# First layer of a two-layer block: where ScalarE takes the last exponents of a chunk, and sixteen blocks written out instead of a loop over pairs

## The chip, the cores and the metric

One core of a Trainium2 chip. The time is the device time of one execution in microseconds (us); lower is better. The engines are TensorE (PE; its weight loads are shown apart as PEld), VectorE (DVE), ScalarE (ACT), GpSimd (POOL) and SyncE (SP), which here only issues DMAs.

## The reference, cut to what matters

Layer 0 is a state-space layer (Mamba 2 style) on 8 images of 1024 tokens and 512 channels; layer 1 is an attention and a mixture of experts. The change lies in layer 0 alone, which computes:

```
zxbcdt = einsum('blc,dc->bld', layernorm(groupnorm(x)), in_proj_w)
z, xBC, dt = split(zxbcdt)                  # 1024, 1152, 16 columns
xBC = silu(causal_conv4(xBC) + b)           # xh, B, C
dt = softplus(dt + dt_bias); A = -exp(A_log)
h[t] = h[t-1]*exp(dt*A) + dt*xh (x) B       # scan over 1024 tokens, 16 heads
y = h.C + D*xh;  y = rmsnorm(y * silu(z)) * rms_w
x = x + relu(batchnorm(conv2d_1x1(y @ out_proj_w.T)))
```

## The kernel before, in words

`first_layer` works through 16 blocks of 512 tokens (t = 0 to 15, two for each image, p = t modulo 2), and each block in 4 chunks of 128 tokens. A block has three kinds of work: **A**, the front half for the block t+1 (layer norm `n0..n3`, transposes and split `b0..b3`, the projection for dt, and the nine column groups `x0..x8` with their convolution); **z**, the eight gate projections `z0..z7` of the block t; and the chunked scan itself, **B**, whose output stage **O** for the chunk c-1 runs inside the chunk c.

Each engine walks through its own hand-written order, and all synchronization is by counting semaphores (`Count`, whose `wait` is line 55). A string such as `ACT_ORDER` gives the steps of one chunk; a step `F1..F5` is a gap that a table (`ACT_FILL` and the like) fills with A and z units, by chunk. So moving a name in a string moves instructions on one engine only. The steps that matter here are:

- `a0..a3` (B): a decay matrix for four heads each. TensorE multiplies (line 674), ScalarE applies a Relu (801) and an Exp (803) and writes `es`, VectorE masks `es` (970), and TensorE uses it in `d0..d3` (645).
- `Ores` (O, VectorE): two operations on the output of the previous chunk (993 and 996, into `xres`); the second frees that chunk's PSUM bank.
- `st` (B): TensorE's state update (691); `sa` (975) adds it on VectorE.
- `z` units: TensorE's 12 matmuls (596 to 598), ScalarE's Tanh (785), VectorE's product (939).
- `n` units: TensorE's transposes (609), VectorE's statistics (861, 864), GpSimd's four small operations (516 to 521), ScalarE's scaling into `tn` (732).
- `x` units: TensorE's projection, ScalarE's copies `raw` and `cv` (774, 779), VectorE's three taps (932), ScalarE's Tanh (724, step `h`), VectorE's product (833).
- `e0`, `e1` (659), `xa`, `xb` (664), `gb` (668), `yo` (683): the start of a chunk on TensorE. `e0` is its first step. The longest VectorE operation of a chunk is `ce` (958), for which `yo` waits.

TensorE's results go through a ring of 6 PSUM banks (`psR`), handed out in the order of `PE_ORDER`; the matmul that takes a bank waits (`free`) until the user of six units before has read it. In chunk 0 that makes `z3` follow `n0`, `st` follow the output of the chunk before (freed by `Ores`), `z5` follow `a3`, `z6` follow `z3`, `z7` follow `n2`.

The chunk's order on TensorE is `... a2 Oss Oout d1 a3 F3 d2 st F4 d3 F5`, and on VectorE `... a2 F2 Orv a3 Ores F3 sa F4`. On every engine the block 0 is written out, then a hardware loop (line 420) runs 7 times over a pair of blocks (1+2, 3+4, ..., 13+14), and the block 15 is written out. Inside the loop the semaphore thresholds depend on the loop's counter, so the waits compare against a register (`L55 REGISTER_ALU` rows in the order below); outside it they are constants.

Of the kernel before, what the change touches and what calls it, by code (L numbers as in the profile page):

```python
# [16 lines left out]
NB, C, L = 8, 512, 1024  # L17
# [45 lines left out]
def first_layer(nc, io, consts, keep, debug=None):  # L63

    ctx = ExitStack()
    with ctx:
        def sb(name, shape, dt=F32):
            return ctx.enter_context(nc.sbuf_tensor(name, shape, dt))

        def sem(name):  # L70
            return ctx.enter_context(nc.semaphore(name))
# [15 lines left out]
        bd = sb("bd", [P, NZ, P])  # L87
# [11 lines left out]
        with ExitStack() as c0:  # L99
# [23 lines left out]
            with nc.Block() as block:  # L123
# [83 lines left out]
                def _(v):  # L207
# [93 lines left out]
                   (1, "F2"): "b0 b1 b2 b3", (1, "F4"): "dt x0", (1, "F5"): "dT x1",  # L301
                   (2, "F1"): "x2", (2, "F2"): "x3", (2, "F3"): "cs x4", (2, "F4"): "x5", (2, "F5"): "x6",
                   (3, "F1"): "x7", (3, "F2"): "t3 x8"}
        ACT_ORDER = "e0 e1 a0 F0 Osq bd F1 a1 F2 a2 F3 a3 F4 F5".split()
        ACT_FILL = {(0, "F1"): "z0 z1", (0, "F2"): "z2", (0, "F3"): "n0 n1 z3 z4", (0, "F4"): "z5 n2 n3 z6", (0, "F5"): "z7",
# [13 lines left out]
        def fill(table, c, s):  # L319
            return table.get((c, s), "").split()  # L320
# [50 lines left out]
        act_names |= {f"x{d}": [f"raw{d}", f"cv{d}"] for d in range(ND)} | {f"h{d}": [f"th{d}"] for d in range(ND - 1)}  # L371
        actA = Count(sem("act_a"), sum((act_names.get(u, []) for u in flat(ACT_ORDER, ACT_FILL)), []))
        actP = Count(sem("act_p"), "abs e et0 et1 wend".split())
# [23 lines left out]
        def walk(engine, order, table, stage_a, stage_z, stage_b, stage_o, before=None):  # L397

            if before:
                before()  # L400
            for n in flat(order, table):
                stage_a(0, 0, n, PRO)

            def slot(t, p, mode):
                for c in range(CH):
                    for s in order:
                        if s[0] == "F":
                            for u in fill(table, c, s):
                                if u[0] == "z":
                                    stage_z(t, p, int(u[1:]), mode)  # L410
                                elif mode != LAST:
                                    stage_a(t + 1, 1 - p, u, mode)
                        elif s[0] != "O":
                            stage_b(t, p, s, c, mode)
                        elif c:
                            stage_o(t, p, s, c - 1, mode)
                        elif mode != FIRST:
                            stage_o(t - 1, 1 - p, s, CH - 1, mode)
            slot(0, 0, FIRST)
            with engine.Fori(0, NB - 1) as b:  # L420
                slot(b * 2 + 1, 1, STEADY)
                slot(b * 2 + 2, 0, STEADY)
            slot(NBLK - 1, 1, LAST)
            for s in order:
                if s[0] == "O":
                    stage_o(NBLK - 1, 1, s, CH - 1, END)
# [10 lines left out]
        with nc.Block() as block:  # L437
            @block.sync
            def _(sp):
# [55 lines left out]
                def stage_o(t, p, s, c, mode):  # L495
                    if s == "Ores":
                        dveO.wait(sp, t, f"o2_{c}")
                        sp.dma_start(t1[bass.ds(t * CH + c, 1)].rearrange("a p n -> p (a n)"), xres[:, c % 2]).then_inc(t1_out[c % 2], 16)

                walk(sp, SP_ORDER, SP_FILL, stage_a, stage_z, stage_b, stage_o, before)  # L500
                for i in range(2):
                    sp.wait_ge(t1_out[i], 16 * (NBLK * CH // 2 + 1))

            @block.gpsimd
            def _(pool):
# [33 lines left out]
                def stage_o(t, p, s, c, mode):  # L539
# [8 lines left out]
                    if s == "Or":  # L548
                        dveO.wait(pool, t, f"rv_{c}")
                        prev(dveO, pool, t, "o1", c)  # L550
                        poolO.inc(nc.gpsimd.tensor_tensor(rr[:, 1:2], rr[:, 0:1], nhalf[:, :], ALU.pow), f"r_{c}")

                walk(pool, POOL_ORDER, POOL_FILL, stage_a, lambda *a: None, stage_b, stage_o)

            @block.tensor
            def _(pe):
# [137 lines left out]
                def stage_o(t, p, s, c, mode):  # L694
# [12 lines left out]
                    peO.inc(mm, f"{s[1:]}_{c}")  # L707

                walk(pe, PE_ORDER, PE_FILL, stage_a, stage_z, stage_b, stage_o)

            @block.scalar
            def _(act):
# [109 lines left out]

                walk(act, ACT_ORDER, ACT_FILL, stage_a, stage_z, stage_b, stage_o)

# [1159 lines left out]
def program(nc, io):  # L1984
    ctx = ExitStack()
    with ctx:
        def sb(name, shape, dt=F32):
            return ctx.enter_context(nc.sbuf_tensor(name, shape, dt))
        consts = {k: sb("k_" + k, [P, P]) for k in _CONSTS1}
        first_layer(nc, io, consts, None)  # L1990
        consts["probs"] = sb("probs", [P, NT // 4])
        attention(nc, io, consts)
        keep = {"wur": sb("wur", [P, 2, FF]), "wuh": sb("wuh", [P, KC, FF], F32R), "wul": sb("wul", [P, KC, FF], F32R), "wdr": sb("wdr", [P, 4, 2, C]), "slot": sb("slot", [P, 2]),
                "rowi": sb("rowi", [P, 2 * E], I32), "blkf": sb("blkf", [P, E, 2])}
        keep["wu_in"] = [ctx.enter_context(nc.semaphore(f"wu_in{i}")) for i in range(2)]
        keep["wd_in"] = [ctx.enter_context(nc.semaphore(f"wd_in{i}")) for i in range(4)]
        routing(nc, io, consts, keep)
        experts(nc, io, consts, keep)
# [63 lines left out]
```

How the kernel before makes its waits and increments, by code:

```python
    def wait(self, engine, t, name, back=0):  # L54
        engine.wait_ge(self.sem, (t + (2 - back)) * self.n + self.at[name] + 1)
# [82 lines left out]
                @block.sync  # L138
                def _(sp):
                    with sp.Fori(0, NB // 2) as h:
                        for q in range(2):
                            sp.wait_ge(gx_used, 2 * h + q + 1)
                            sp.dma_start(gx[:, q], io["x_ch"][bass.ds(2 * h + q, 1)].rearrange("b (k p) n -> p (b k) n", p=P)).then_inc(gx_ins[q], 16)
                    sp.wait_ge(win_hi, 2)
                    sp.dma_start(wsplit[:, :, 0].rearrange("t p n -> p t n"), winh[:, :, :].bitcast(F32)).then_inc(ws_out, 16)
                    sp.wait_ge(win_lo, 1)
                    sp.dma_start(wsplit[:, :, 1].rearrange("t p n -> p t n"), win[:, :, :]).then_inc(ws_out, 16)
                    sp.wait_ge(ws_out, 32)
# [1 line left out]
                @block.gpsimd  # L150
                def _(pool):
                    for dst, src in loads:
                        pool.dma_start(dst, src).then_inc(w_in, 16)
                    nc.gpsimd.memset(nhalf[:, :], -0.5).then_inc(p_s, 1)
                    pool.wait_ge(p_s, 1)
                    nc.gpsimd.memset(csN[32:64, :, :], 1.0).then_inc(p_m, 1)
                    pool.wait_ge(p_m, 1)
                    nc.gpsimd.memset(bd[:, :, :], 0.0).then_inc(p_m, 1)
                    pool.wait_ge(p_m, 2)
                    pool.wait_ge(w_in, 16 * len(loads))
                    pool.wait_ge(p_s, 1)
```

## Time and profile before

| | us |
|---|---|
| median of 3 runs | 5074.79 (5074.06 to 5077.03) |
| the profiled execution, own time | 5077.55 |
| its span in the trace | 5075.7 |
| first layer, about | 35 to 2530 |
| PE busy over the span | 4196.8 (83%) |
| DVE busy | 2840.4 (56%) |
| ACT busy | 1699.1 (33%) |
| POOL busy | 927.1 (18%) |
| DMA, mean | 90 GB/s |

The busy shares are means over the whole kernel. The chain that ended last reaches back only a few us from the end, so the first layer has to be read from its own stretch: which engine is never idle for long there, and what ends its idle times.

### The profile page before, as it was taken

The numbers are of one execution on the slowest core, as the hardware profiler recorded it, in microseconds if no ns is written. First come the engines' busy times: TensorE is split into PE (matmuls) and PEld (weight loads), VectorE is DVE, ScalarE is ACT, GpSimd is POOL, SyncE is SP. The second block draws the span as 40 slices with busy tenths as digits, with TensorE's granted clock in tenths as the row PEclk, the third lists the DMA queues.
The fourth block names the chain that finished last, engine by engine and source line by source line (L and its number), as shares of the span: only waits on it lengthen the run. The fifth ranks groups of instructions, "written<-read, shape, count | busy, mean of one in ns | idle before, by whom it ended". The sixth has DMA issues, their size and how long they took to land. (4 is left out here: it accounts for less than half of the span.)

```text
span 5075.7 us, 63190 instructions
## 1 busy us (share of the span) xinstructions
PE 4196.8 (83%) x19160; PEld 2929.9 (58%) x19160; DVE 2840.4 (56%) x5096; ACT 1699.1 (33%) x2714; POOL 927.1 (18%) x1049
## 2 busy tenths in 40 slices
PE   2799899889989989899767877778771399999998
PEld 1566666656666666666445554455541277777776
DVE  5566666666676666666344444444446455555553
ACT  1444444443444444444221111111110144444443
POOL 3122222222222222222100000000001122222221
PEclk8899999999999999999878887788875699999999
DMA  8222222222222222222110111110111155555553
GB/s 304 88 94 83 89 84 90 87 80 95 86 89 81 97 85 83 94 87 82 57 41 36 42 39 43 49 42 33 39 45 47 55 152 152 152 151 151 151 152 79
DMA packets 162308, 454.90 MB, mean 90 GB/s; under 512 B 21752, under 2 KB 24136, under 8 KB 161568
## 3 DMA queue, kind: packets, MB, share of 16 engines
q1 hardware_dynamic: 143536, 401.94, 23.4%
q0 software_dynamic: 18416, 48.55, 4.6%
q8 instruction: 182, 2.98, 0.2%
q14 instruction: 174, 1.43, 0.1%
HBM read 371.48 MB, written 79.44 MB: 89 GB/s over the span
## 5 line engine op out<-in xcount | busy, mean ns | idle before, releaser
L970 DVE TENSOR_TENSOR es<-es,gm 128x512 f32<-128x512 f32 x256 | 250.4, 983 | 475.6 <-ACT es L803 475.4
L596 PE MATMUL ring<-xnh,wt 128*128 128x512 f32 x1152 | 499.0, 433 | 17.8 <-ACT xnh L743 6.5
L597 PE MATMUL ring<-xnl,wt 128*128 128x512 f32 x1152 | 470.4, 408 | 0.0
L598 PE MATMUL ring<-xnh,wt 128*128 128x512 f32 x1152 | 469.4, 407 | 0.0
L706 PE MATMUL ring<-wcf,yb 128*128 128x512 f32 x1024 | 460.1, 602 | 0.0
L932 DVE SCALAR_TENSOR_TENSOR cv<-raw,cw,cv 128x512 f32<-128x512 f32 x432 | 352.2, 815 | 99.3 <-ACT cv L779 73.9
L1857 ACT CAST wdh<-wdr 128x1024 fp32r<-128x1024 f32 x176 | 184.2, 1048 | 471.2 <-PE psD L1842 289.1
L706 PEld LDWEIGHTS ring<-wcf,yb 128*128 128x128 f32 x1024 | 191.6, 192 | 217.3 <-issue 217.3
L1927 DVE TENSOR_TENSOR wdl<-wdr,wdh 128x1024 fp32r<-128x1024 f32 x176 | 215.3, 1225 | 177.8 <-ACT wdh L1857 177.8
L596 PEld LDWEIGHTS ring<-xnh,wt 128*128 128x128 f32 x1152 | 230.3, 200 | 136.8 <-issue 53.1
L1955 DVE TENSOR_TENSOR al<-av,ah 128x512 fp32r<-128x512 f32 (+1 forms) x176 | 121.8, 692 | 325.6 <-ACT ah L1874 325.6
L1827 PE MATMUL psU<-xgh,wuh 128*128 128x512 f32 (+1 forms) x704 | 280.7, 399 | 11.1 <-DVE xgl L1936 11.1
L1840 PE MATMUL psD<-wdh,ah 128*128 128x512 f32 x704 | 282.6, 401 | 0.0
L1842 PE MATMUL psD<-wdh,al 128*128 128x512 f32 x704 | 278.8, 396 | 0.0
L1828 PE MATMUL psU<-xgl,wuh 128*128 128x512 f32 (+1 forms) x704 | 278.6, 396 | 0.0
L1829 PE MATMUL psU<-xgh,wul 128*128 128x512 f32 (+1 forms) x704 | 278.1, 395 | 0.0
L1841 PE MATMUL psD<-wdl,ah 128*128 128x512 f32 x704 | 278.0, 395 | 0.0
L1266 PE MATMUL qO<-wop,q 128*128 128x512 f32 x512 | 266.3, 668 | 6.7 <-issue 3.2
L533 POOL TENSOR_TENSOR xw<-xdt,smb 128x1024 f32<-128x1024 f32 x64 | 121.8, 1902 | 761.0 <-DVE xdt L953 659.8
L598 PEld LDWEIGHTS ring<-xnh,wt 128*128 128x128 f32 x1152 | 228.1, 198 | 53.8
L597 PEld LDWEIGHTS ring<-xnl,wt 128*128 128x128 f32 x1152 | 230.6, 200 | 43.0
L1226 PE MATMUL qA<-hTh,wh 128*128 128x512 f32 x512 | 229.8, 449 | 3.2 <-DVE hTl L1372 3.0
(308 smaller groups left out, 8349.3 us busy)
## 6 DMA issues: line engine op xcount, KB each, us to landing
wt<-win_split SPq DMA_DIRECT2D x288, 512.0 KB, 3.3
wdr<-in_w_down SPq DMA_DIRECT2D x176, 512.0 KB, 3.6
wur<-in_w_up SPq DMA_DIRECT2D x32, 682.5 KB, 5.0
rows<-xrow SPq DMA_DIRECT2D x64, 272.0 KB, 2.1
gx<-in_x_ch SPq DMA_DIRECT2D x8, 2048.0 KB, 14.1
xc<-in_x_ch SPq DMA_DIRECT2D x16, 1024.0 KB, 5.3
xres<-in_x_tok SPq DMA_DIRECT2D x64, 256.0 KB, 3.5
tokens<-xres SPq DMA_DIRECT2D x64, 256.0 KB, 2.1
```

Source lines behind the costliest of these rows:

```text
L596: nc.tensor.matmul(out[:, :], wt[:, s, 0, q], xnh[:, i, :], start=(i == 0), stop=False)
L597: nc.tensor.matmul(out[:, :], wt[:, s, 0, q], xnl[:, i, :], start=False, stop=False)
L598: mm = nc.tensor.matmul(out[:, :], wt[:, s, 1, q], xnh[:, i, :], start=False, stop=(i == KC - 1))
L706: mm = nc.tensor.matmul(out[:, :], yb[:, d, :], wcf[:, d, :], start=(d == 0), stop=(d == NZ - 1))
L932: dveA.inc(nc.vector.scalar_tensor_tensor(cv[:, d % 3], raw[:, d % 2, j:j + BLK], cw[:, d, j:j + 1], cv[:, d % 3], ALU.mult, ALU.add), f"c ...
L1266: mm = nc.tensor.matmul(psO[c % 2][:, :], q[:, p, k, c * P:(c + 1) * P], wop[:, p, k, :], start=(k == 0), stop=(k == KC - 1))
L1827: nc.tensor.matmul(bank[0:m, :], wuh[:, k, fs], xh[:, k, :], start=(k == 0), stop=False)
L1828: nc.tensor.matmul(bank[0:m, :], wuh[:, k, fs], xl[:, k, :], start=False, stop=False)
L1829: mm = nc.tensor.matmul(bank[0:m, :], wul[:, k, fs], xh[:, k, :], start=False, stop=(k == KC - 1))
L1840: nc.tensor.matmul(psD[b][:, :], ah[:, f, ts], wdh[:, r, e, :], start=(f == 0), stop=False)
L1841: nc.tensor.matmul(psD[b][:, :], ah[:, f, ts], wdl[:, r, e, :], start=False, stop=False)
L1842: mm = nc.tensor.matmul(psD[b][:, :], al[:, f, ts], wdh[:, r, e, :], start=False, stop=(f == FT - 1))
```

## The change

Two edits. On ScalarE, `a3` (Relu and Exp of the last four heads) moves ahead of the fill `F3`, in every chunk. So that `n0` and `n1` still stand ahead of `a3`, they get a fill of their own, `F6`, in front of it. In chunk 0 `z3 z4` now come behind `a3`, and in `F4` the units `n2 n3` come ahead of `z5`; in chunk 2 `cs x4 h3` come behind `a3`. In chunks 1 and 3 `F3` is empty. The orders of the other engines stay as they are. And `engine.Fori` becomes a Python `for`: all 16 blocks are written out on every engine.

```diff
-        ACT_ORDER = "e0 e1 a0 F0 Osq bd F1 a1 F2 a2 F3 a3 F4 F5".split()
-        ACT_FILL = {(0, "F1"): "z0 z1", (0, "F2"): "z2", (0, "F3"): "n0 n1 z3 z4", (0, "F4"): "z5 n2 n3 z6", (0, "F5"): "z7",
+        ACT_ORDER = "e0 e1 a0 F0 Osq bd F1 a1 F2 a2 F6 a3 F3 F4 F5".split()
+        ACT_FILL = {(0, "F1"): "z0 z1", (0, "F2"): "z2", (0, "F6"): "n0 n1", (0, "F3"): "z3 z4", (0, "F4"): "n2 n3 z5 z6", (0, "F5"): "z7",
...
-            with engine.Fori(0, NB - 1) as b:
+            for b in range(NB - 1):
                 slot(b * 2 + 1, 1, STEADY)
                 slot(b * 2 + 2, 0, STEADY)
```

ScalarE, chunk 0 of a block (the block 0 is shown). 732 is `n`, 785 a Tanh of `z`, 801 and 803 are the Relu and Exp of `a3`:

```order
 L732 ACTIVATE tn<-ring,lrs 128x512 x2
-L785 ACTIVATE zs<-ring 128x512 x2
-L801 ACTIVATE es<-ring 128x512
-L803 ACTIVATE es<-es 128x512
-L785 ACTIVATE zs<-ring 128x512
-L732 ACTIVATE tn<-ring,lrs 128x512 x2
-L785 ACTIVATE zs<-ring 128x512 x2
+L801 ACTIVATE es<-ring 128x512
+L803 ACTIVATE es<-es 128x512
+L785 ACTIVATE zs<-ring 128x512 x2
+L732 ACTIVATE tn<-ring,lrs 128x512 x2
+L785 ACTIVATE zs<-ring 128x512 x3
```

The exponents of `a3` now stand before the two gate units `z3 z4`, and `n2 n3` before `z5`.

ScalarE, chunk 2. 759 is `cs`, 774 and 779 are `x4`, 724 is `h3`:

```order
+L801 ACTIVATE es<-ring 128x512
+L803 ACTIVATE es<-es 128x512
 L759 ACTIVATE etot<-ring 64x32 x2
 L774 ACTIVATE raw<-ring 128x512
 L779 ACTIVATE cv<-ring,cb,cw 128x512
 L724 ACTIVATE xs<-cv 128x512
-L801 ACTIVATE es<-ring 128x512
-L803 ACTIVATE es<-es 128x512
```

Here `a3` passes `cs`, `x4` and `h3`.

TensorE, from the last step `d3` of the block 0 into the loop, before:

```order
L645 MATMUL yacc<-es,xdt 64x128 x4
L420 UNCONDITIONAL_BRANCH
L420 ISA
L55 ISA
L659 MATMUL ring<-csT,selq 128x128 x4
L55 ISA x2
L664 MATMUL ring<-k_ident,xs 128x128 x4
L55 REGISTER_ALU
L664 MATMUL ring<-k_ident,xs 128x128 x4
L55 REGISTER_ALU
L659 MATMUL ring<-csT,selq 128x128 x4
```

and the same place in the changed kernel:

```order
L645 MATMUL yacc<-es,xdt 64x128 x4
L659 MATMUL ring<-csT,selq 128x128 x4
L664 MATMUL ring<-k_ident,xs 128x128 x8
L659 MATMUL ring<-csT,selq 128x128 x4
L668 MATMUL ring<-cm,bm 128x128
```

The branch and the register instructions are gone, the matmuls stand in the same order as before.

## Rows read from the trace of the kernel before

**Rows 1.** Busy us in one block; columns: window, length, engines, clock share, DMA.

```profile
475.00:622.00 147.00, 133.82 (x696) 90.71 (x696) 96.39 (x161) 62.58 (x105) 34.96 (x41) 0.95 0.26 87
```

**Rows 2.** Waits, 300 to 2500 us; columns: total us, times, longest us.

```profile
PE yacc L683 <- DVE ce L958: 58.3, 31, 2.4
...
PE ring L691 <- DVE xres L996: 51.4, 15, 3.5
...
PE ring L659 <- issue: 19.2, 6, 3.5
```

**Rows 3.** Timeline of PE, block 2, chunk 0: start, us, idle before.

```profile
505.70 0.39 PE L674 MATMUL ring<-rhsA,csN 51*128 51x512 bf16 x1
...
516.61 1.98 PE L691 MATMUL ring<-xw,bt 128*64 128x512 f32 x4 [3.37 <-DVE xres L996]
```

**Rows 4.** Timeline of ACT, block 2, chunk 0.

```profile
512.69 0.60 ACT L785 ACTIVATE zs<-ring 128x512 f32<-128x512 f32 x1 [3.01 <-PE ring L598]
...
513.81 0.63 ACT L803 ACTIVATE es<-es 128x512 f32<-128x512 f32 x1
```

**Rows 5.** Timeline of DVE, block 2, chunk 0.

```profile
514.47 0.69 DVE L970 TENSOR_TENSOR es<-es,gm 128x512 f32<-128x512 f32 x1 [11.43 <-ACT es L803]
...
515.87 0.69 DVE L996 SCALAR_TENSOR_TENSOR xres<-ring,xres 128x512 f32<-128x512 f32 x1
```

**Rows 6.** Timeline of PE, block 0 (written out): `st`, then each following `e0`.

```profile
227.05 1.03 PE L691 MATMUL ring<-xw,bt 128*64 128x512 f32 x4
...
237.27 0.39 PE L659 MATMUL ring<-csT,selq 48*128 48x128 bf16 x4
...
268.24 0.39 PE L659 MATMUL ring<-csT,selq 48*128 48x128 bf16 x4
...
301.19 0.40 PE L659 MATMUL ring<-csT,selq 48*128 48x128 bf16 x4
...
329.87 0.39 PE L659 MATMUL ring<-csT,selq 48*128 48x128 bf16 x4
```

**Rows 7.** Timeline of PE in the loop: the `e0` of blocks 2, 3, 14 and 15.

```profile
475.97 0.39 PE L659 MATMUL ring<-csT,selq 48*128 48x128 bf16 x4
...
528.47 0.40 PE L659 MATMUL ring<-csT,selq 48*128 48x128 bf16 x4
...
561.17 0.39 PE L659 MATMUL ring<-csT,selq 48*128 48x128 bf16 x4
...
594.40 0.39 PE L659 MATMUL ring<-csT,selq 48*128 48x128 bf16 x4
...
626.98 0.60 PE L659 MATMUL ring<-csT,selq 48*128 48x128 bf16 x4 [3.54 <-issue]
...
678.48 0.40 PE L659 MATMUL ring<-csT,selq 48*128 48x128 bf16 x4
...
2359.46 0.40 PE L659 MATMUL ring<-csT,selq 48*128 48x128 bf16 x4
...
2388.42 0.40 PE L659 MATMUL ring<-csT,selq 48*128 48x128 bf16 x4
```

**Rows 8.** Timelines of ACT, DVE and PE in chunk 2 and into chunk 3.

```profile
583.71 0.39 ACT L759 ACTIVATE etot<-ring 64x32 f32<-64x32 f32 x2
...
587.63 0.58 ACT L801 ACTIVATE es<-ring 128x512 f32<-128x512 f32 x1
...
588.91 0.69 DVE L970 TENSOR_TENSOR es<-es,gm 128x512 f32<-128x512 f32 x1 [1.10 <-ACT es L803]
...
605.15 1.04 PE L683 MATMUL yacc<-ce,bd 128*128 128x128 f32 x7 [1.45 <-DVE ce L958]
...
737.23 0.69 DVE L970 TENSOR_TENSOR es<-es,gm 128x512 f32<-128x512 f32 x1 [1.76 <-ACT es L803]
```

**Rows 9.** The page's DMA queues that bring in instructions: packets, MB, share.

```profile
q8 instruction: 182, 2.98, 0.2%
q14 instruction: 174, 1.43, 0.1%
```

## The prediction, made before the changed kernel ran

> **What bounds the kernel now.** The page's chain reaches only a few us back from the end, so I read the first layer from its own stretch: first the busy time of one block, then the list of waits, then the timelines of PE, ACT and DVE where the waits are. In a block of 147 us PE is busy 133.8, DVE 96.4, ACT 62.6 [rows 1]: PE sets the pace, and whatever delays a matmul lengthens the block. What is left of PE's time are a few waits that come back in every block. The largest are: `yo` for VectorE's `ce` (58.3 us, 31 times), `st` for the second `Ores` operation (51.4 us, 15 times, up to 3.5 each), and the first matmul behind the loop's back-branch, which waits for nothing but "issue" (19.2 us, 6 times) [rows 2]. The two edits aim at the last two.
>
> **Part 1, chunk 0: the exponents ahead of `z3 z4`.** The matmul `a3` is there at 505.70 [rows 3], but ACT has `z3` and `z4` first; `z4` can begin only when PE has finished it, at 512.69, and the Exp of `a3` follows at 513.81 [rows 4]. DVE has been idle for 11.43 us when it masks at 514.47, and only then runs `Ores`, whose last operation starts at 515.87 [rows 5]. `st` needs the PSUM bank that this frees, so PE stands still for 3.37 us until 516.61 [rows 3]. In the new order the Relu starts when the matmul is done: 505.70+0.39=506.1. Relu and Exp end about 1.3 later, mask and `Ores` about 2.1 after that, at 509.5. PE wants to start `st` at 516.61-3.37=513.24, so the bank is free 3.7 us early. Does another wait take its place? In block 0, where no output stage is due in chunk 0 and every other wait of `st` is the same, `st` runs with no idle before it [rows 6]. `z5` follows the bank of `a3` and `z6` that of `z3`: both are freed earlier than before. `z3` still finds `n0` scaled ahead of it. `n2 n3` now stand ahead of `z5` on ACT: they wait for DVE's statistics and GpSimd, which move up with the mask, and `z5` itself cannot be finished by PE before about 517. Nothing that ACT passes over is late.
>
> The stall has a second price. `st` takes 1.98 us behind it and 1.03 in block 0 [rows 3, 6], the two levels of TensorE's clock (1.2 and 2.4 GHz). From `st` to the next `e0` it is 528.47-516.61=11.86 us in block 2 [rows 3, 7], and 237.27-227.05=10.22 in block 0 [rows 6], with the same matmuls between. So the gain is 3.37+1.64=5.0 us a block, and 15 blocks have it (all but the first) [rows 2]: **75 us**. Low end: the clock does not recover, 51 us. High end: in some blocks the low clock lasts about a microsecond longer, which would go as well, 88 us.
>
> **Part 1, chunk 2: the exponents ahead of `cs x4 h3`.** ACT starts `cs` at 583.71 and `a3` at 587.63 [rows 8]; with `a3` in front, it is done about 2.4 us sooner, before DVE asks for it. DVE then loses its wait ahead of the mask: 1.10 us in an even block, 1.76 in an odd one [rows 8]. From this mask on DVE has no idle time until the `ce` of chunk 3, for which PE waits 1.45 us [rows 8], after shorter waits for DVE at `e1` and `a0`. So this stretch is paced by DVE, and what DVE gains, PE gains, as long as PE's own waits in it (about 2.8 us together) aren't used up. `cs` on ACT ends at about 585.5, earlier than DVE needs it, and `x4` still waits for PE at 585.9. 15 blocks have A work: 8x1.10+7x1.76=**21 us**; between 0 (another wait steps in) and 26.
>
> **Part 2, the branch.** On the way from the last `e0` of a block to the next block's first, a pass with the branch takes 626.98-594.40=32.58 us, one without (block 14, where the loop ends) 2388.42-2359.46=28.96 [rows 7]: 3.6 more. A part of that is given back: the chunk behind the branch takes 678.48-626.98=51.50, one with no branch before it 528.47-475.97=52.50 [rows 7], since PE then has to wait for DVE's `Ores` and `sa`, which the branch covers. Net 2.6 us, 6 times: **16 us**. Low end 6x1.6=10 (the give-back differs by up to a us between blocks), high end 6x3.54=21 [rows 7].
> On this place two pages of the Trainium skill differ. "Advanced Engine Details and Errata", section Control Flow Timing, states about 108 ns for a compare-and-branch; by it the six branches would be worth under 1 us. "Runtime: NRT & Kernel Launch", section Instruction fetch mechanics, says that instructions are prefetched in sequence only, and that a taken branch out of the current window stalls until its target is fetched. The 3.54 us of "issue" agree with the second.
>
> **Part 2, the registers.** The written-out block 0 shows what constants save. Chunk 2 takes 301.19-268.24=32.95 there and 594.40-561.17=33.23 in the loop; chunk 3 takes 329.87-301.19=28.68 against 28.96 [rows 6, 7], with the same work. Both lie in the stretch that DVE paces; where PE paces itself (chunks 0 and 1) I count nothing. 0.56 us in each of the 14 blocks of the loop: **8 us**; between 0 and 12.
>
> **The sum.** 75+21+16+8=120 us. The profiled execution took 5077.55, 2.8 above the median of the runs before; 5077.55-120=4957.6, and against the median 5074.79-120=4955.
>
> **The rivals.**
> (a) The stall of `st` is gone, but the low clock stays. PE falls to the low clock at several places of a block anyway (0.95 on average [rows 1]); were the stretch behind `st` to remain slow, 15x1.64=25 us would go, and if `yo` of chunk 1, behind its wait for `ce`, ran slow in more blocks than now, up to some 12 more. Time: 4955+37=4992. For it: chunk 1 of block 2 takes 561.17-528.47=32.70, that of block 0 268.24-237.27=30.97 [rows 6, 7]. Against: in block 0 the same `st` is fast with waits not far ahead of it.
> (b) DVE's gain in chunk 2 and the registers' is used up by the next wait, on ACT's exponents or on PE's own matmuls: 29 us less, 4984.
> (c) The change does not do what it says: `st` waits for something that ends nearly as late, for instance GpSimd's `xw`. Then only 45 us are left, 5030. Against it: block 0, where `st` has no such wait.
> (d) Slower: the written-out code is not delivered fast enough. One stall of the branch kind costs 3.1 to 3.5 us (19.2/6=3.2 on average [rows 2]). The gain is 120/14=8.6 us a block, so from three such stalls in each block of the former loop on, the kernel is slower: with four it is 14x4x3.2=179 us lost, 5134. Against it: the loads of instructions come to 4.4 MB [rows 9] for 63190 executed instructions, 70 bytes for each, so the loop's body is brought in anew on every pass already, and inside its two blocks PE runs on with no such stall; nor is there one in the blocks 0 and 15.
>
> **How the numbers follow.** The forecast has 0.74; its own range, with half of the ends given above, is 4937 to 4975. (a) 0.10, (b) 0.10, (c) 0.03, (d) 0.02, and 0.01 for anything else near no change. To hold 8 in 10 the range goes from 4932 to 4986, which takes in (b) and a part of (a). About 0.2% (10 us) is what a measurement of this kernel can tell from no change. Only (d) is slower; faster 0.97, within 0.2% 0.01, slower 0.02.
>
> **What would show it.** In the profile of the changed kernel: the row `st` <- `xres` is gone from PE's waits, and `st` takes 1.03 in every block; `st` to the next `e0` takes 10.2; the mask of `a3` in chunk 2 follows the operation before it with no idle; no "issue" wait of 3 us at 659 in the first layer, and at the block boundaries behind even blocks the short waits for `xres` and `st` appear instead; chunk 2 takes about 31.5 to 32 us in place of 33. A block should take about 139 us and be even between odd and even blocks. Wrong it would be if `st` still has idle time before it, if `yo` of chunk 3 waits longer than 1.45 by what DVE gained, if PE's clock share in a block does not rise above 0.95, or if "issue" waits are scattered over the blocks. The attention and the experts must take what they took.

## The result, and the profile after

The changed kernel takes 4951.14 us (median of 4 runs, 4939.5 to 4953.32), the kernel before 5074.43 in the runs beside it: the ratio is 0.9756, with a 95% interval of 0.9735 to 0.9777. That is 123 us less; 4955 was forecast, 120 less. The profiled execution took 4953.32 us, its span is 4951.5, and it ran 57221 instructions where it had been 63190.

The waits of PE after, 290 to 2400 us (total us, times, longest); compare with [rows 2]:

```profile
PE yacc L683 <- DVE ce L958: 55.4, 31, 2.3
PE ring L668 <- DVE st L975: 26.5, 15, 1.8
PE yacc L645 <- DVE es L970: 22.6, 18, 1.7
...
PE ring L664 <- DVE xres L996: 6.4, 15, 0.4
```

Both targets are gone: there is no row of `st` (691) waiting for `xres`, and none of 659 waiting for "issue". What has grown are the short waits at the block boundary: `gb` (668) waits for `sa` in all 15 blocks (9 times before), `xa` (664) for `xres` in 15 (9 before). `yo` still waits for `ce` 31 times.

The same place as [rows 3 to 5], block 2, chunk 0, after; first ACT, then DVE, then PE (start, us, idle before):

```profile
502.16 0.60 ACT L801 ACTIVATE es<-ring 128x512 f32<-128x512 f32 x1 [0.63 <-PE ring L674]
502.79 0.63 ACT L803 ACTIVATE es<-es 128x512 f32<-128x512 f32 x1
505.13 0.60 ACT L785 ACTIVATE zs<-ring 128x512 f32<-128x512 f32 x1 [1.71 <-PE ring L598]
```

```profile
503.46 0.69 DVE L970 TENSOR_TENSOR es<-es,gm 128x512 f32<-128x512 f32 x1 [4.76 <-ACT es L803]
504.07 0.75 DVE L993 SCALAR_TENSOR_TENSOR ring<-ring,rr,bias_bc 128x512 f32<-128x512 f32 x1
504.86 0.69 DVE L996 SCALAR_TENSOR_TENSOR xres<-ring,xres 128x512 f32<-128x512 f32 x1
```

```profile
509.12 1.03 PE L691 MATMUL ring<-xw,bt 128*64 128x512 f32 x4
...
519.34 0.39 PE L659 MATMUL ring<-csT,selq 48*128 48x128 bf16 x4
```

The Relu waits only for its matmul, DVE's idle time has gone from 11.43 to 4.76 us, and the bank is free at 504.86+0.69=505.55, 3.6 us before `st` takes it at 509.12 without idle and in 1.03 us. To the next `e0` it is 519.34-509.12=10.22 us, as in block 0 of the kernel before [rows 6]; it is 10.2 us in every block.

Busy us in blocks 3 and 4 (window, length, PE, PEld, DVE, ACT, POOL, clock share, DMA), against [rows 1]:

```profile
612.00:751.00 139.00, 131.14 (x704) 89.80 (x704) 95.64 (x162) 62.73 (x105) 36.22 (x41) 0.98 0.27 92
751.00:890.00 139.00, 131.85 (x693) 90.05 (x688) 95.33 (x157) 62.19 (x104) 34.62 (x40) 0.96 0.26 90
```

A block takes about 138.5 us in place of 146.7 (means of the blocks 0 to 14), and the mean granted clock in the two blocks shown is 0.98 and 0.96 in place of 0.95.

**Most of the runs in one table.** The starts of `e0` on PE cut each block into its four chunks. Summed over the blocks 0 to 14, in us:

| kernel | chunk 0 | chunk 1 | chunk 2 | chunk 3 | time, us (median) | beside it, before |
|---|---|---|---|---|---|---|
| before | 779.3 | 473.9 | 495.5 | 451.6 | | |
| changed | 696.5 | 477.8 | 490.9 | 412.5 | 4951.1 | 5074.4 |
| chunk0_only | 698.7 | 476.5 | 495.6 | 451.6 | 4995.0 | 5074.7 |
| chunk2_only | 774.1 | 470.6 | 493.3 | 438.8 | 5057.1 | 5074.7 |
| act_only | 696.4 | 484.5 | 493.2 | 439.1 | 4980.7 | 5076.0 |
| unroll_only | 785.8 | 464.8 | 492.3 | 427.3 | 5050.6 | 5076.0 |
| one_branch | 778.4 | 478.7 | 495.6 | 434.6 | 5065.5 | 5074.7 |
| ce_first | 699.4 | 446.1 | 488.0 | 394.2 | 4907.2 | 5076.0 |
| xw_late | 703.3 | 449.2 | 488.0 | 385.3 | 4898.4 | 5071.8 |

Each row is one profiled execution, and the time of one kernel varies with the clock from execution to execution: the four of the changed kernel took from 4953.32 us (mean granted clock 0.911) to 4939.5 (0.914). From the first `e0` to that of block 15 the changed kernel is 122.6 us shorter. Block 15 lies outside the table, although its `st` had the stall too: from its first `e0` to its last `d3` it is another 6.9 us shorter (115.4 to 108.5). The work before the first `e0` and all that follows block 15 took 2.1 and 3.1 us longer, so the whole span is 124.2 us shorter.

### The profile page after: what moved, and what is told of

Its sections match the earlier page's. It is cut to its first block and busy times, and to the rows that moved or that the text cites. A ratio compares the mean times of both kernels' runs of the same rounds, so it can differ in the third digit from the quotient of the medians.

```text
span 4951.5 us, 57221 instructions
## 1 busy us (share of the span) xinstructions
PE 4145.6 (84%) x19160; PEld 2906.2 (59%) x19160; DVE 2848.0 (58%) x5096; ACT 1700.9 (34%) x2714; POOL 938.2 (19%) x1049
## 3 DMA queue, kind: packets, MB, share of 16 engines
q14 instruction: 126, 1.03, 0.1%
## 5 line engine op out<-in xcount | busy, mean ns | idle before, releaser
L596 PE MATMUL ring<-xnh,wt 128*128 128x512 f32 x1152 | 487.8, 423 | 12.6 <-ACT xnh L743 6.5
L598 PE MATMUL ring<-xnh,wt 128*128 128x512 f32 x1152 | 460.9, 400 | 0.0
L596 PEld LDWEIGHTS ring<-xnh,wt 128*128 128x128 f32 x1152 | 223.4, 194 | 117.7 <-issue 43.6
L598 PEld LDWEIGHTS ring<-xnh,wt 128*128 128x128 f32 x1152 | 222.4, 193 | 51.7
```

Of the source, the lines that this page charges most:

```text
L596: nc.tensor.matmul(out[:, :], wt[:, s, 0, q], xnh[:, i, :], start=(i == 0), stop=False)
L598: mm = nc.tensor.matmul(out[:, :], wt[:, s, 1, q], xnh[:, i, :], start=False, stop=(i == KC - 1))
```

## The experiments

### The two halves of the change

**act_only**: ScalarE's new order, the loop kept.

```diff
-            for b in range(NB - 1):
+            with engine.Fori(0, NB - 1) as b:
```

> The new order on ScalarE alone, the loop with its branch kept. Theory: the stall of st goes (5.0 us in 15 blocks, 75) and chunk 2 and 3 together gain 1.1 (even) and 1.76 (odd) us, 21: 96 us, so about 4978. Behind the branch chunk 0 takes 51.5-5.0=46.5 us and still has its 11 or 12 slow matmuls. Rival: the 14 us by which chunk 0 gained more than its stall (82.8 instead of 69 net) belong to this edit, through a clock that stays high: then about 4964, and fewer slow matmuls behind the branch.

Measured: 4980.65 us, ratio 0.9815 (0.9798 to 0.9831), 95 us less, where the first theory asked for 96. That it comes so close is luck in part: by the table above, chunk 0 gained more than the 75 us expected for `st`, chunk 1 gave some back, and chunks 2 and 3 gained 15 us instead of 21. In the trace the wait of `st` is gone, and "issue" is untouched:

```profile
PE ring L659 <- issue: 19.2, 6, 3.5
```

The chunks say that the low clock moved to another place. Counting the single matmuls of the projections (596 to 598) that take 0.58 us or more in place of 0.39, there are 228 in blocks 0 to 15 before and about 140 here; the stretch behind `st` has none from block 1 on. But chunk 1 takes 32.5 to 32.7 us in 12 of 15 blocks where it was 32.7 in 5, because its `yo` runs at the low clock (about 3.6 us in place of 2.05): of the 83 us that chunk 0 gained, chunk 1 gave 10.6 back. Block 15 is 6.4 us shorter besides.

**unroll_only**: all blocks written out, ScalarE's order as before.

```diff
-            with engine.Fori(0, NB - 1) as b:
+            for b in range(NB - 1):
```

> The sixteen blocks written out, ScalarE's order as before. Theory: branch 16 us and registers 8 us make 24, plus some 10 us if the low clock behind each branch (11 or 12 matmuls at 0.2 us more, 2.4 us) goes with it: 5040 to 5050. st keeps its 3.4 us wait in 15 blocks. Rival: the written-out code brings nothing beyond the branch's net 2.6 us, 6 times: 5058.

Measured: 5050.56 us, ratio 0.9954 (0.9937 to 0.9971), 25 us less, against 24 in the prediction's sum. The further 10 us that the clock might have brought did not come: the count of slow matmuls is 228, as before. The two halves add up within what the intervals allow: 95+25=120 against 123 for both. `st` waits as before:

```profile
PE ring L691 <- DVE xres L996: 50.5, 15, 3.4
```

**one_pass**: one loop body of 14 blocks that runs once.

```diff
-            with engine.Fori(0, NB - 1) as b:
-                slot(b * 2 + 1, 1, STEADY)
-                slot(b * 2 + 2, 0, STEADY)
+            with engine.Fori(0, 1) as b:
+                for i in range(NB - 1):
+                    slot(b * 14 + (i * 2 + 1), 1, STEADY)
+                    slot(b * 14 + (i * 2 + 2), 0, STEADY)
```

> The 14 blocks of the loop stand in one loop body that runs once: no branch is taken, the waits still compare against registers, ScalarE's order as before. It parts the branch from the registers. Theory: 16 us (up to 26 with the clock), 5048 to 5058, with chunk 2 at 33.2 and chunk 3 at 28.9 us in even blocks as in the loop, against 32.95 and 28.7 with constants. Rival: all the gain of the written-out form is the branch: same time as with everything written out, within 3 us.

Measured: 5046.11 us, ratio 0.9945 (0.9928 to 0.9962). It does not part what it was meant to part: with a single pass the counter is a constant, and no wait of the first layer on PE uses a register any more. So it only repeats unroll_only (5050.56, the intervals overlap), and shows no cost of the loop's frame where no branch is taken: PE's branch instruction took 0.09 us here, while each of the six taken ones in the kernel before is followed by more than 3 us of "issue".

**one_branch**: three pairs in the body, two passes, the last pair written out; ScalarE's order as before.

```diff
-            with engine.Fori(0, NB - 1) as b:
-                slot(b * 2 + 1, 1, STEADY)
-                slot(b * 2 + 2, 0, STEADY)
+            with engine.Fori(0, 2) as b:
+                for i in range(3):
+                    slot(b * 6 + (i * 2 + 1), 1, STEADY)
+                    slot(b * 6 + (i * 2 + 2), 0, STEADY)
+            slot(13, 1, STEADY)
+            slot(14, 0, STEADY)
```

> ScalarE's order as before; the loop's body holds three pairs and runs twice, the last pair is written out. One branch is taken instead of six, the waits of 12 blocks still compare against registers. Theory: chunk 3 in even blocks takes 28.9 us except before the one branch (32.2), chunk 2 keeps 33.2 (even) and 32.9 (odd): five branches at 2.1 to 2.6 us net, 11 to 13 us, 5062 to 5065; the registers' 8 us, by which the written-out form is faster (5050), are missing. Rival: the registers cost nothing, 5052, and chunk 2 takes 32.9 and 32.7.

Measured: 5065.5 us, ratio 0.9982 (0.9973 to 0.9992), 9 us less. This is the run that parts branch and registers. PE's timeline at the one branch, behind block 6 (the line numbers are 3 higher):

```profile
1180.22 0.39 PE L662 MATMUL ring<-csT,selq 48*128 48x128 bf16 x4
...
1212.58 0.60 PE L662 MATMUL ring<-csT,selq 48*128 48x128 bf16 x4 [3.31 <-issue]
```

This chunk 3 takes 32.36 us, and the even blocks with no branch behind them 28.95 to 29.00, as block 14 of the kernel before (28.96). Five such chunks at 3.3 us are 16.5 of the 17.0 us by which chunk 3 shrinks. The registers are seen in the same run: chunk 2 takes 33.2 to 33.4 in the even blocks whose waits compare against registers and 32.93 in block 14, written out; in odd blocks 32.85 to 32.89 against 32.72 in block 13. In unroll_only it is 32.9 and 32.7 everywhere. The rival, that registers cost nothing, asked for 5052 us and for 32.9 and 32.7 in chunk 2, and both missed. The lengths are the firm part. Of the 15 us in time between this run and unroll_only, chunks 2 and 3 hold 10.7 (the one branch included); chunk 1 is 13.9 longer, as it runs at the low clock in 8 blocks here and in none there, and chunk 0 is 7.4 shorter. Whether that shift of the clock comes from the registers is not shown.

### ScalarE's order, chunk by chunk

**chunk0_only** and **chunk2_only** keep the loop and move `a3` in one chunk. The first puts chunk 2's units back in front:

```diff
-                    (2, "F3"): "cs x4 h3", (2, "F4"): "x5 h4"
+                    (2, "F6"): "cs x4 h3", (2, "F4"): "x5 h4"
```

and the second does that for chunk 0:

```diff
-                    (0, "F6"): "n0 n1", (0, "F3"): "z3 z4", (0, "F4"): "n2 n3 z5 z6"
+                    (0, "F6"): "n0 n1 z3 z4", (0, "F4"): "z5 n2 n3 z6"
```

> The loop kept, and a3 moved ahead on ScalarE in chunk 0 alone; cs x4 h3 stay ahead of a3 in chunk 2. Theory: the stall of st goes whole, 75 to 83 us in chunk 0; chunks 2 and 3 stay at their old lengths (33.2 and 32.9 us; 28.6 odd). About 4995. With the other part (15 us by chunk lengths where both are in) it should add up to the 95 us measured for both. Rival: the two parts overlap, and this one alone gives 85 or more of the 95.

> The loop kept, and a3 moved ahead on ScalarE in chunk 2 alone. Theory, as corrected by the trace of both together: the mask loses its wait (1.10 us even, 1.76 odd), but the next operation, Ores, now waits 0.44 us for GpSimd's rr, which the wait had covered: 0.66 and 1.32 us a block, 15 us, so about 5061. Rival, the prediction's own figure: 21 us, 5055. st keeps its wait in chunk 0.

Measured: 4995.0 (ratio 0.9839, 0.9822 to 0.9855), 79.7 us less; and 5057.06 (0.9967, 0.9954 to 0.9979), 17.6 less. The sum is 97, both together gave 95: no overlap of the parts is seen. In the second run chunks 2 and 3, where the edit acts, are 15.1 us shorter (2.3 and 12.8), which the corrected theory expected; the profiled execution was the fastest of six, and in it chunks 0 and 1, which the edit does not touch, are 5.2 and 3.3 us shorter, with chunk 1 at the low clock in 3 blocks and not in 5. The correction stands on these rows of DVE in the changed kernel, chunk 2 of block 2 (compare the 588.91 row of [rows 8]):

```profile
578.11 0.15 DVE L988 TENSOR_SCALAR rr<-ring 128x1 f32<-128x1 f32 x1
578.17 0.68 DVE L970 TENSOR_TENSOR es<-es,gm 128x512 f32<-128x512 f32 x1
579.37 0.76 DVE L993 SCALAR_TENSOR_TENSOR ring<-ring,rr,bias_bc 128x512 f32<-128x512 f32 x1 [0.51 <-POOL rr L551]
```

The mask's wait is gone, as forecast. But `Ores` needs GpSimd's `rr`, which starts from the tiny operation at 578.11, and waits 0.51 us for it (0.44 in the kernels with the loop). The old wait had covered that. So DVE gains 1.10-0.44=0.66 us in even blocks and 1.76-0.44=1.32 in odd ones. PE gains about the same: in chunk2_only chunks 2 and 3 together are 0.64 us shorter in the even block 14 and 1.35 in the odd block 13. What goes from PE's waits is that of `e1` in chunk 3, which the kernel before had in 15 blocks:

```profile
PE ring L659 <- DVE st L975: 10.8, 15, 0.9
```

**z3_first**: `z3` ahead of `a3`, only `z4` behind it, else the changed kernel.

```diff
-                    (0, "F6"): "n0 n1", (0, "F3"): "z3 z4"
+                    (0, "F6"): "n0 n1 z3", (0, "F3"): "z4"
```

> The changed kernel, but in chunk 0 ScalarE takes z3 ahead of a3 and only z4 behind it. It tests the slack: a3 is done 3.7 us before st needs the bank, and z3's Tanh is ready 3.0 us later than a3's matmul. Theory: the bank comes free within 0.3 us of the moment at which PE wants it, so st waits 0 to 0.3 us and the time is that of the changed kernel, 4951, within 6 us. Rival (st follows ScalarE's order with no slack): st waits 3 us again, 4990 or more.

Measured: 4958.96 (2 runs, 4952.27 to 4965.65), ratio 0.9773 (0.9754 to 0.9793); its interval overlaps that of the changed kernel. PE's waits have no row of `st`, and chunk 0 sums to 698.7. The bank now comes free 0.12 to 0.17 us before `st` takes it. So the slack is real: 3.4 of the 3.6 us are spent here at no cost that can be seen, and it is `z4` alone that must not stand in front.

**f4_old**: the changed kernel with the old order in `F4`.

```diff
-                    (0, "F4"): "n2 n3 z5 z6"
+                    (0, "F4"): "z5 n2 n3 z6"
```

> The changed kernel, but with z5 ahead of n2 n3 on ScalarE as before the change. The prediction counted the swap at nothing: z7 needs n2's bank, and both orders free it in time. Theory: 4951 within 6 us, and no new wait of z7 or e0 for tn. Rival: tn of n2 behind the Tanh of z5 (about 3 us later) delays z7 in 15 blocks, 10 us or more.

Measured: 4943.61 (2 runs, 4934.27 to 4952.94), ratio 0.975 (0.9726 to 0.9773), chunk sums 698.4, 479.5, 490.9 and 412.2. No new wait: the swap behind `a3` is worth nothing that can be told, as counted.

### What is late next

`yo`'s wait for `ce` is the largest left. `gm` and `bt` are VectorE's two short operations of the step `gb`, ahead of `ce`. On GpSimd `xw` (533) prepares the input of `st`, and `Ot` (543 to 547) sums the squares that ScalarE makes in `Osq`; PE's `ss` (701) needs these sums. `bd` on ScalarE copies the state for `yo`. **ce_first** takes `ce` ahead of `gm` and `bt` on DVE:

```diff
-        DVE_ORDER = "Oyg xa xb gb ce a0 F0 a1 F1 a2 F2 Orv a3 Ores F3 sa F4".split()
+        DVE_ORDER = "Oyg xa xb ce gb a0 F0 a1 F1 a2 F2 Orv a3 Ores F3 sa F4".split()
...
-        dveB = Count(sem("dve_b"), per_chunk("xa", "xb", "gm", "bt", "ce", "m0", "m1", "m2", "m3"))
+        dveB = Count(sem("dve_b"), per_chunk("xa", "xb", "ce", "gm", "bt", "m0", "m1", "m2", "m3"))
```

> The changed kernel, and VectorE takes ce ahead of gm and bt. yo waits for ce in chunks 1 and 3 of nearly every block (31 waits); gm and bt are 0.28 and 0.21 us long. If that wait is set by VectorE's own queue, each falls by about 0.45 us: 14 us, so about 4937. If gb's mask is then late for d0, or ScalarE's second exponent is what ce waits for, it stays at 4951.

Measured: 4907.22 us, ratio 0.9668 (0.9652 to 0.9685): 44 us below the changed kernel, where 14 were expected. Both theories miss the size. The wait for `ce` (2.26 us in chunk 1, 1.34 in chunk 3) is gone, with only 0.94 us for `bd` left in chunk 1, and chunk 1 has lost the low clock in the 8 blocks that had it. The reason why the wait went is in the groups by line, 290 to 2300 us (busy us, mean ns | idle); first the changed kernel, then ce_first:

```profile
L958 DVE TENSOR_TENSOR ce<-ce,cm 128x1024 f32<-128x1024 f32 x58 | 166.6, 2873 | 0.0
...
L533 POOL TENSOR_TENSOR xw<-xdt,smb 128x1024 f32<-128x1024 f32 x58 | 110.3, 1902 | 615.1 <-DVE xdt L953 281.9 <-issue 234.5 <-ACT sq L821 98.7
```

```profile
L533 POOL TENSOR_TENSOR xw<-xdt,smb 128x1024 f32<-128x1024 f32 x60 | 166.4, 2773 | 652.2 <-DVE xdt L953 403.4 <-issue 234.4 <-PE ring L669 14.5
...
L958 DVE TENSOR_TENSOR ce<-ce,cm 128x1024 f32<-128x1024 f32 x60 | 73.0, 1217 | 0.1
```

`ce` went from 2.87 us to 1.22 while GpSimd's `xw` went from 1.90 to 2.77: what counts is not the half microsecond of queue but who comes first. In the changed kernel, block 2, chunk 1, DVE and then POOL:

```profile
523.56 2.87 DVE L958 TENSOR_TENSOR ce<-ce,cm 128x1024 f32<-128x1024 f32 x1
```

```profile
523.45 1.90 POOL L533 TENSOR_TENSOR xw<-xdt,smb 128x1024 f32<-128x1024 f32 x1 [12.85 <-issue]
```

`xw` begins 0.11 us ahead and ends at 525.35; `ce` ends 1.08 us after that, about its own length. In ce_first `ce` begins 0.22 us ahead of `xw`, at the same place:

```profile
512.42 1.22 DVE L958 TENSOR_TENSOR ce<-ce,cm 128x1024 f32<-128x1024 f32 x1
```

```profile
512.64 2.76 POOL L533 TENSOR_TENSOR xw<-xdt,smb 128x1024 f32<-128x1024 f32 x1 [12.89 <-issue]
```

**xw_late** tests this without touching DVE: on GpSimd `xw` goes behind `Ot`, else the changed kernel.

```diff
-        POOL_ORDER = "s0 xw Ot dec F1 Or F2".split()
+        POOL_ORDER = "s0 Ot xw dec F1 Or F2".split()
```

> The changed kernel, with GpSimd's xw (128x1024, 1.90 us) behind Ot instead of ahead of it. It tests why ce became so short when it was moved (2.87 us in the changed kernel, 1.22 us once it started 0.2 us ahead of xw). Theory: VectorE's and GpSimd's operations on SBUF hold each other up, so with GpSimd idle for the first 1 to 1.5 us of ce (until ScalarE has squared the output), ce takes 1.2 to 2.0 us in place of 2.87 with VectorE's order unchanged, and yo's waits fall. Rival: ce is short because of its new place in VectorE's own queue; then it stays at 2.87 here.

Measured: 4898.36 us (2 runs, 4892.52 to 4904.21), ratio 0.966 (0.9641 to 0.968). `ce` in its old place in DVE's queue:

```profile
L958 DVE TENSOR_TENSOR ce<-ce,cm 128x1024 f32<-128x1024 f32 x60 | 80.8, 1346 | 0.0
```

1.35 us on average in place of 2.87: the rival, that its place in DVE's own queue made it short, is refuted. The kernel before shows how the two operations hold each other up. In the 56 chunks of its blocks 1 to 14 `xw` begins 0.07 to 0.37 us ahead of `ce` and takes 1.90 or 1.91 every time, and `ce` ends 1.08 or 1.09 us after it, however late it began. In ce_first `xw` begins 0.18 to 0.22 us behind `ce` and ends 1.76 or 1.77 after it. So the second does nearly all of its work after the first has ended (1.08 of 1.22 us, 1.76 of 1.90). The Trainium skill, "SBUF — State Buffer", section SBUF: two separate sides, states that VectorE and GpSimd share a pair of SBUF ports under an exclusive lock: whichever starts first holds it for its whole instruction and the other blocks, and a VectorE operation with two SBUF inputs takes part in it against a GpSimd operation that reads SBUF. The traces agree.

**bd_first** (ce_first, and on ScalarE `bd` ahead of `Osq`) and **xw_bd** (xw_late, with the same edit):

```diff
-        ACT_ORDER = "e0 e1 a0 F0 Osq bd F1 a1 F2 a2 F6 a3 F3 F4 F5".split()
+        ACT_ORDER = "e0 e1 a0 F0 bd Osq F1 a1 F2 a2 F6 a3 F3 F4 F5".split()
```

> The changed kernel with ce ahead of gm and bt, and on ScalarE bd ahead of Osq. With ce first, yo in chunk 1 waits 0.94 us for bd, 16 times; the square (1.04 us) stands ahead of bd. Theory: the wait goes, 10 to 15 us off 4907: about 4895. Rival: the square, now 1.24 us later, delays GpSimd's sums and Oss, or moves xw and ce onto each other: no gain or a loss.

> The changed kernel with xw behind Ot on GpSimd and bd ahead of Osq on ScalarE; VectorE's order as in the changed kernel. Theory: ce is alone on SBUF from its start to its end (the square, and with it Ot, comes 1.24 us later), so it takes 1.22 us in both chunks with a wait, and yo no longer waits for bd (14.2 us in 15 waits before). About 4885 to 4898, the lowest time of the series. Rival: as between ce_first and bd_first, the wait removed is given back in the next chunk's start and by the low clock: 4898 or more.

Measured: 4901.19 (ratio 0.9666, 0.965 to 0.9683) and 4899.0 (0.9657, 0.964 to 0.9673). The wait for `bd` goes, but neither ratio can be told from that of the run it builds on (0.9668 and 0.966). In bd_first PE's `ss` now waits for GpSimd's sums, as the rival said:

```profile
PE ring L701 <- POOL sq L547: 12.2, 15, 1.8
```

In xw_bd `yo` waits for `ce` instead (9.1 us, 15 times), and `d2` in chunk 1 waits 0.9 us for its mask where it was 0.2 in xw_late. The lower end of the expectation was not reached. The four ratios from ce_first to xw_bd have intervals that overlap; these kernels take 44 to 53 us less than the changed kernel by their medians.

## Why the prediction was right, point by point

| term | forecast, us | by the times | by chunk lengths |
|---|---|---|---|
| stall of `st`, and its clock | 75 | 79.7 | 80.6 in chunk 0, and 6.4 in block 15; 2.6 given back in chunk 1 |
| `a3` ahead in chunk 2 | 21 | 17.6 | 15.1 |
| branch and registers | 16+8 | 25.4 | 30.2, of it 9.1 in chunk 1 and -6.5 in chunk 0 |
| sum; both edits together | 120 | 123.3 | 122.6, and 6.9 in block 15 |

The first three rows are chunk0_only, chunk2_only and unroll_only, each against the kernel before; the last row is the changed kernel itself and not their sum. The chunk lengths are those of blocks 0 to 14.

**The stall of `st`** was right in mechanism and nearly in size. The bank is free 3.6 us early (3.7 said), `st` has no idle and takes 1.03, and `st` to `e0` is the forecast 10.2 us. The part of the clock was taken from block 2, 1.64 us. Over blocks 1 to 14 of the kernel before it is 1.97 on average, because in four of them `st` to `e0` takes 13.0 to 13.1 us and not 11.9; the forecast had this as its high end. Block 0, written out and without the output stage, was the right stand-in: its rows had shown the new state of this stretch before it existed.

**Chunk 2** was mis-sized, 21 for 15 to 18. The step that failed is "what DVE gains, PE gains", with DVE's gain put at the full 1.10 and 1.76 us: the next operation had a wait of its own, for GpSimd's `rr`, behind the one that went. The forecast also looked for the gain in chunk 2 (31.5 to 32 us). Most of it came in chunk 3 (28.73 us in unroll_only, 27.91 in the changed kernel in even blocks; 28.24 and 27.02 in odd ones), since `e1`, whose wait goes, stands behind `e0` of chunk 3. Chunk 2 shrank in even blocks only by what the registers cost, 33.2 to 32.9; in odd ones it went from 32.87 to 32.53, by both.

**The branch** at 2.6 us net came out near the mark: one_branch gained 9.2 us by its times and 13.0 by chunk lengths for five branches, 1.8 to 2.6 each, with about 1.1 us for the registers of its two written-out blocks included. But the step to the net figure was wrong, and that it fits is luck in part. The prediction took the give-back of 1.0 us from an odd block behind a branch (51.50) and an even one with none (52.50). In one_branch the odd blocks with no branch ahead take 51.5 to 51.8 in chunk 0, just as behind a branch. The waits for `Ores` and `sa` do appear there (0.46 and 1.83 us), but behind the branch more matmuls run at the low clock (16 slow ones, against 9 to 12). What was given back in one_branch is in chunk 1, which runs at 32.7 in 8 blocks in place of 5.

**The registers**: 0.56 us a block was forecast from blocks 0 and 14. unroll_only shows 0.33+0.24 in even and 0.16+0.40 in odd blocks for chunks 2 and 3.

**The clock** was the least certain part, and rival (a) came true in one half: chunk 1 takes 32.6 us in 8 blocks of 15 where it was 32.7 in 5, and in 12 with ScalarE's order alone. It did not spoil the sum, because the other half went the other way: slow matmuls at the start of chunk 0 have vanished in most odd blocks. That the two cancelled was luck; the sum held neither. Of the slow matmuls counted above there are 108 in the changed kernel, against 228. In the two halves alone it is about 140 and 228: written out without the stall gone, nothing of it improves. Also wrong was that odd and even blocks would be alike: odd ones take 135.1 to 139.6 us, even ones from block 2 on 138.0 to 141.2. Which blocks keep the low clock varies from kernel to kernel, and no run was made to find what decides it; that stays open.

**The range** does not follow from its ends. Half of the ends named for the four terms gives 4941.5 to 4984.5 around 4955, and not 4937 to 4975; the measured time lies in both.

**The rivals** (b) and (c) are out, but for the 0.44 us of `rr`, a next wait such as (b) has in mind: chunk 3 shrank as DVE did, and `xw` was no bound for `st`, which has no idle before it. So is (d), the slower one: PE's waits of the changed kernel have no "issue" row of 3 us in the first layer, and the queues that load instructions brought in less than before [rows 9]:

```profile
q8 instruction: 163, 2.67, 0.2%
q14 instruction: 126, 1.03, 0.1%
```

## What to carry to other kernels

Look for a block of the same work that already runs in the form or state that the change would bring (here the written-out first block): lengths from one fixed instruction to the next, taken in both, price a stall, a branch and register compares at once, with what the clock adds. When a wait is removed, look at the very next instruction on that engine: it may have a wait of its own that the first one covered. And compare the duration of a long VectorE operation with that of a like one elsewhere: `yb`, 128x1024 too, took 1.22 us all along while `ce` took 2.87. The wait list named `ce` as what PE waited for, but not why it was late.

## What the runs showed of the hardware that was not expected

A VectorE operation on SBUF (128x1024, f32, two inputs) took 2.87 us when a GpSimd operation had begun 0.11 us before it, and 1.22 us when it began 0.22 us ahead of that operation, which then took 2.76 in place of 1.90. A third of a microsecond in the order of two starts was worth 44 us of the kernel (ce_first), more than a third of what both edits of the change brought together.

PE stood idle for 3.1 to 3.5 us behind each taken back-branch, and a loop body that runs once cost nothing that the times could show (one_pass).
